# Expert tiles: rows and activations turned by VectorE in 32x32 blocks instead of by TensorE

**Trace summary.** The page is one execution under the profiler, slowest core; times in us unless marked ns, Lnnn a source line. Parts: engine busy times, 40 slices in busy tenths (PEclk is TensorE's granted clock), DMA queues, the critical chain, the costliest instruction groups (busy, mean ns, idle before and its releaser), DMA issues. The chain is left out here.

```text
span 988.2 us, 17901 instructions
## 1 busy us (share of the span) xinstructions
PE 918.3 (93%) x5592; PEld 801.5 (81%) x5593; DVE 412.5 (42%) x740; ACT 324.9 (33%) x905; POOL 489.3 (50%) x347
## 2 busy tenths in 40 slices
PE   3699997899999999999999999999979899999877
PEld 2477775799999999999999989999967687777665
DVE  6834873522222222122212212222117864973893
ACT  4324662412221222122212221222125544561483
POOL 2505770570841922918419275540005874776675
PEclk9899999799999999999999999999999999999989
DMA  9303546462452632634526355332114115113311
GB/s 339 104 27 133 199 182 259 158 209 89 151 183 80 202 122 83 217 133 154 180 80 200 125 179 183 107 108 80 70 59 153 33 55 191 42 42 99 115 44 64
DMA packets 47440, 129.24 MB, mean 131 GB/s; under 512 B 5488, under 2 KB 10608, under 8 KB 47408
## 3 DMA queue, kind: packets, MB, share of 16 engines
q1 hardware_dynamic: 22128, 64.52, 19.8%
q10 hardware_dynamic: 18000, 40.44, 11.4%
q0 software_dynamic: 7280, 23.86, 7.3%
HBM read 81.03 MB, written 29.88 MB: 112 GB/s over the span
## 5 line engine op out<-in xcount | busy, mean ns | idle before, releaser
L86 PE MATMUL bank<-whi,xTh 128*128 x624 | 218.9, 351 | 3.7 <-DVE xTl L1326 3.7
L88 PE MATMUL bank<-whi,xTl 128*128 x624 | 216.5, 347 | 0.0
L87 PE MATMUL bank<-wlo,xTh 128*128 x624 | 215.0, 345 | 0.0
L1080 POOL CAST whi<-shared 128x1536 fp32r<-128x1536 f32 (+2 forms) x49 | 67.6, 1379 | 232.5 <-PE bank L1207 181.0
L1321 DVE TENSOR_TENSOR act<-act,bank 128x384 f32<-128x384 f32 x78 | 42.9, 550 | 290.8 <-ACT act L1260 290.7
L1087 POOL TENSOR_TENSOR wlo<-shared,whi 128x1536 fp32r<-128x1536 f32 (+1 forms) x42 | 151.0, 3594 | 3.4
L1260 ACT ACTIVATE act<-bank 128x384 f32<-128x384 f32 x78 | 39.3, 504 | 282.8 <-PE bank L88 278.4
L86 PEld LDWEIGHTS bank<-whi,xTh 128*128 128x128 f32 x624 | 118.5, 190 | 5.7 <-issue 4.0
L87 PEld LDWEIGHTS bank<-wlo,xTh 128*128 128x128 f32 x624 | 118.6, 190 | 2.3
L88 PEld LDWEIGHTS bank<-whi,xTl 128*128 128x128 f32 x624 | 118.2, 189 | 0.4
L86 PE MATMUL bank<-whi,aTh 128*128 x234 | 95.4, 408 | 3.2 <-DVE aTh L1336 3.2
(11 more groups left out here) (245 smaller groups left out, 1712.1 us busy)
## 6 DMA issues: line engine op xcount, KB each, us to landing
shared<-in_experts SPq DMA_DIRECT2D x28, 768.0 KB, 4.7
actr<-act ACTq DMA_DIRECT2D x39, 448.0 KB, 3.1
shared<-in_experts SPq DMA_DIRECT2D x14, 832.0 KB, 4.5
xrow<-dispatched_rows ACTq DMA_DIRECT2D x39, 256.0 KB, 2.7
expert_rows<-ysb ACTq DMA_DIRECT2D x39, 256.0 KB, 2.0
xb<-in_x SPq DMA_DIRECT2D x4, 1024.0 KB, 8.7
first_raw<-in_experts SPq DMA_DIRECT2D x4, 768.0 KB, 8.6
res<-in_x SPq DMA_DIRECT2D x12, 256.0 KB, 4.5
```

The costliest lines, as they stand in the source:

```text
L86: nc.tensor.matmul(out, hi, rhi, start=first, stop=False)
L87: nc.tensor.matmul(out, hi, rlo, start=False, stop=False)
L88: return nc.tensor.matmul(out, lo, rhi, start=False, stop=last)
L1080: return eng.activation(dst, src, ACT.Copy) if eng is nc.scalar else eng.tensor_copy(dst, src)
```

**Starting point.**

| what | before |
|---|---|
| time, median of 3 runs | 989.27 us (988.45 to 990.86) |
| the profiled execution: time, span | 989.74 us, 988.2 us |
| busy over the span: TensorE, VectorE, ScalarE, GpSimd | 918.3, 412.5, 324.9, 489.3 us |
| busy in the expert stage, 300 to 400 us: TensorE, VectorE, ScalarE, GpSimd | 100.00, 23.41, 21.59, 43.28 us |
| granted TensorE clock, 300 to 400 us | 1.00 |
| share of the DMA engines' time, 300 to 400 us | 0.39 |

**Task.**

```
x   = inputs                                   # 2048 rows (4 x 512) of 512 features
xn  = layernorm(x)
out = x + attention(xn) + ffn(xn)

def ffn(x):                                    # 8 experts, the best 2 for each row, F = 800
    probs = softmax(x @ gate_w.T)              # top 2, weights normalised to sum 1
    h1, h3 = x @ w1[e].T, x @ w3[e].T          # 512 -> 800
    act = silu(h1) * h3
    y[e] = act @ w2[e].T                       # 800 -> 512
    return sum of the two weighted y[e]
```

**Patch.** VectorE's transpose turns blocks of 32x32 elements and leaves each block where it is. For the rows of a tile, the load from DRAM now permutes the blocks: four DMAs, one for each group of 32 partitions, each with pieces of 32 floats; one VectorE transpose of 128x512 then writes the finished turn into a PSUM bank. For the activations VectorE does 32 transposes per tile, each of which reads 32 partitions and writes 32 others: sixteen for the first half of the features (three blocks of 32 each) and sixteen for the second (four blocks each), into `aT` in SBUF. The DMA from `act` to `actr` and both groups of TensorE turns go. The short last block of the features now stands first in `act` and `aT`, and the weights are ordered to suit. The order of the work of ScalarE and VectorE within a tile changes too.

The diff, cut (semaphores and the reordering of the weights on the host are left out):

```diff
@@ -1040,24 +1040,24 @@
 
 
         whi, wlo = sb("whi", [P, 2 * WCOLS], F32R), sb("wlo", [P, 2 * WCOLS], F32R)
-        xrow = sb("xrow", [P, DM], F32R)
+        xrow = sb("xrow", [P, DM])
         xTh, xTl = sb("xTh", [P, DC, P], F32R), sb("xTl", [P, DC, P], F32R)
-        act, actr = sb("act", [P, AC * P]), sb("actr", [P, AC * P], F32R)
-
+        act = sb("act", [P, AC * P])
+
+        aT = sb("aT", [P, AC, P])
         aTh, aTl = sb("aTh", [P, AC, P], F32R), sb("aTl", [P, AC - 1, P], F32R)
         ysb = sb("ysb", [P, DM])
 
-        hA1, hA3, hB1, hB3, tA, tB, tX, yP = banks
+        hA1, hA3, hB1, hB3, xT, yP = banks[0:6]
 
...
@@ -1163,17 +1163,11 @@
         @block.tensor
         def _(pe):
             mm = nc.tensor.matmul
-            def transpose_rows(n):
-
-                pe.wait_ge(row_loaded, n * 16)
-                for c in range(DC):
-                    last = nc.tensor.transpose(tX[:, c * P:(c + 1) * P].bitcast(F32R), xrow[:, c * P:(c + 1) * P],
-                                               t["identr"][:])
-                last.then_inc(xT_done, 1)
-
             def up(n, part, base, at):
 
                 f = (FA, FB)[part]
+                if not isinstance(n, int) or n:
+                    pe.wait_ge((actA, actB)[part], n)
                 for w in range(2):
                     pe.wait_ge(lo_split, base + (2 * part + w + 1))
                     bank = ((hA1, hA3), (hB1, hB3))[part][w]
@@ -1184,16 +1178,6 @@
                                             c == 0, c == DC - 1)
                 last.then_inc((hA_done, hB_done)[part], 1)
 
-            def transpose_act(n):
-
-                pe.wait_ge(act_moved, n * 16)
-                for c in range(AC):
-                    bank, o = (tA, c * P) if c < 3 else (tB, (c - 3) * P)
-                    cols = slice(c * P, (c + 1) * P) if c < AC - 1 else slice(FF, FF + 3 * FLAST)
-                    last = nc.tensor.transpose(bank[0:cols.stop - cols.start, o:o + P].bitcast(F32R), actr[:, cols],
-                                               t["identr"][:])
-                last.then_inc(aT_done, 1)
-
             def down(n, base, at):
 
                 pe.wait_ge(lo_split, base + NPC)
@@ -1203,8 +1187,8 @@
                     pe.wait_ge(y_copied, n - 1)
                 for c in range(AC - 1):
                     w = bass.ds(at + (PIECE_AT[4] + c * DM), DM)
-                    three_passes(nc, yP[:, :], aTh[:, c, :], aTl[:, c, :], whi[:, w], wlo[:, w], c == 0, False)
-                last = mm(yP[:, :], aTh[0:3 * FLAST, AC - 1, :], whi[0:3 * FLAST, bass.ds(at + PIECE_AT[NPC - 1], DM)],
+                    three_passes(nc, yP[:, :], aTh[:, c + 1, :], aTl[:, c, :], whi[:, w], wlo[:, w], c == 0, False)
+                last = mm(yP[:, :], aTh[0:3 * FLAST, 0, :], whi[0:3 * FLAST, bass.ds(at + PIECE_AT[NPC - 1], DM)],
                           start=False, stop=True)
                 last.then_inc(y_done, 1)
 
@@ -1213,56 +1197,53 @@
                 at = pe.value_load(tile_slots[0:1, bass.ds(n, 1)], min_val=0, max_val=WCOLS)
                 return base, at
 
-            def tile(n, before=True, after=True):
+            def tile(n, before=True):
 
                 base, at = place(n)
                 pe.wait_ge(xT_hi, n + 1)
                 pe.wait_ge(xT_lo, n + 1)
                 up(n, 0, base, at)
-                if before:
-                    transpose_act(n)
                 up(n, 1, base, at)
-                if after:
-                    transpose_rows(n + 2)
                 if before:
                     down(n, *place(n - 1))
 
-            transpose_rows(1)
             tile(0, before=False)
             tile(1)
-            with pe.Fori(2, EXPERT_TILES - 1) as n:
+            with pe.Fori(2, EXPERT_TILES) as n:
                 tile(n)
-            tile(EXPERT_TILES - 1, after=False)
-            transpose_act(EXPERT_TILES)
             down(EXPERT_TILES, *place(EXPERT_TILES - 1))
 
         @block.scalar
         def _(a):
             s = nc.scalar
             def load_rows(n):
-                a.dma_start(xrow[:].bitcast(F32), xg_d[bass.ds(n * P, P), :]).then_inc(row_loaded, 16)
+                rows = xg_d[bass.ds(n * P, P), :].rearrange("(i b) (c j a) -> j b c i a", i=4, j=4, c=DC)
+                if not isinstance(n, int) or n:
+                    a.wait_ge(x_turned, n)
+                for j in range(4):
+                    a.dma_start(xrow[32 * j:32 * (j + 1), :].rearrange("b (c i a) -> b c i a", c=DC, i=4), rows[j])\
+                        .then_inc(row_loaded, 16)
 
             def hi_xT(n):
-                a.wait_ge(xT_done, n)
-                s.activation(xTh[:], tX[:].rearrange("p (c t) -> p c t", c=DC), ACT.Copy).then_inc(xT_hi, 1)
+                a.wait_ge(x_turned, n)
+                if not isinstance(n, int) or n > 1:
+                    a.wait_ge(hB_done, n - 1)
+                s.activation(xTh[:], xT[:].rearrange("p (c t) -> p c t", c=DC), ACT.Copy).then_inc(xT_hi, 1)
 
             def hi_aT(n):
-                a.wait_ge(aT_done, n)
-                s.activation(aTh[:, 0:3, :], tA[:, 0:3 * P].rearrange("p (c t) -> p c t", c=3), ACT.Copy)
-                s.activation(aTh[:, 3:AC, :], tB[:].rearrange("p (c t) -> p c t", c=4), ACT.Copy).then_inc(aT_hi, 1)
+                a.wait_ge(turnedA, n)
+                a.wait_ge(turnedB, n)
+                if not isinstance(n, int) or n > 1:
+                    a.wait_ge(y_done, n - 1)
+                s.activation(aTh[:], aT[:], ACT.Copy).then_inc(aT_hi, 1)
 
             def gate_part(n, part):
 
                 a.wait_ge((hA_done, hB_done)[part], n + 1)
                 if not isinstance(n, int) or n:
-                    a.wait_ge(act_moved, n * 16)
-                f0, f = (0, FA)[part], (FA, FB)[part]
+                    a.wait_ge((turnedA, turnedB)[part], n)
+                f0, f = (P + FB - FLAST, P - FLAST)[part], (FA, FB)[part]
                 s.activation(act[:, f0:f0 + f], (hA1, hB1)[part][:, 0:f], ACT.Silu).then_inc((siluA, siluB)[part], 1)
-
-            def move_act(n):
-                a.wait_ge(actA, n + 1)
-                a.wait_ge(actB, n + 1)
-                a.dma_start(actr[:].bitcast(F32), act[:]).then_inc(act_moved, 16)
 
             def store_y(n):
 
@@ -1274,15 +1255,14 @@
                 a.dma_start(y_d[bass.ds((n - 1) * P, P), :], ysb[:]).then_inc(y_stored, 16)
 
             def tile(n, before=True, after=True, fetch=True):
-                gate_part(n, 0)
                 if before:
                     hi_aT(n)
+                gate_part(n, 0)
                 gate_part(n, 1)
                 if after:
                     hi_xT(n + 2)
                     if fetch:
                         load_rows(n + 2)
-                move_act(n)
                 if before:
                     store_y(n)
 
@@ -1311,41 +1291,62 @@
 
                 d.wait_ge((siluA, siluB)[part], n + 1)
                 d.wait_ge((hA_done, hB_done)[part], n + 1)
-                f0, f = (0, FA)[part], (FA, FB)[part]
+                at, f0 = (P + FB - FLAST, P)[part], (0, FLAST)[part]
                 if part:
-                    f -= FLAST
                     more = [P, P // FLAST - 1, FLAST]
-                    v.tensor_tensor(act[:, FF:].rearrange("p (r c) -> p r c", c=FLAST),
-                                    act[:, FF - FLAST:FF].unsqueeze(1).to_broadcast(more),
-                                    hB3[:, f:f + FLAST].unsqueeze(1).to_broadcast(more), ALU.mult)
-                v.tensor_tensor(act[:, f0:f0 + f], act[:, f0:f0 + f], (hA3, hB3)[part][:, 0:f], ALU.mult)\
+                    v.tensor_tensor(act[:, 0:P - FLAST].rearrange("p (r c) -> p r c", c=FLAST),
+                                    act[:, P - FLAST:P].unsqueeze(1).to_broadcast(more),
+                                    hB3[:, 0:FLAST].unsqueeze(1).to_broadcast(more), ALU.mult)
+                v.tensor_tensor(act[:, at:at + FA], act[:, at:at + FA], (hA3, hB3)[part][:, f0:f0 + FA], ALU.mult)\
                     .then_inc((actA, actB)[part], 1)
+
+            def turn_x(n):
+                d.wait_ge(row_loaded, n * (4 * 16))
+                if not isinstance(n, int) or n > 1:
+                    d.wait_ge(xT_hi, n - 1)
+                    d.wait_ge(xT_lo, n - 1)
+                v.transpose(xT[:], xrow[:]).then_inc(x_turned, 1)
 
             def lo_xT(n):
                 d.wait_ge(xT_hi, n)
-                v.tensor_tensor(xTl[:], tX[:].rearrange("p (c t) -> p c t", c=DC), xTh[:].bitcast(F32),
-                                ALU.subtract).then_inc(xT_lo, 1)
+                if not isinstance(n, int) or n > 1:
+                    d.wait_ge(hB_done, n - 1)
+                v.tensor_tensor(xTl[:], xT[:].rearrange("p (c t) -> p c t", c=DC), xTh[:].bitcast(F32), ALU.subtract).then_inc(xT_lo, 1)
+
+            def turn_act(n, part):
+                d.wait_ge((actA, actB)[part], n + 1)
+                if not isinstance(n, int) or n:
```

(40 more changed lines are left out.)

**Effect.** The edit cost 7.4% of the run time.

The changed kernel took 1063.57 us (median of 4 runs, 1061.77 to 1064.36) against 989.41 us before: a ratio of 1.0741 with a 95% interval of 1.0721 to 1.0762. It is 74 us slower.

The account below looks back on a forecast made before the run. TensorE was taken to set the tile, about 14 us; removing 0.84 us a tile gave 33 us in 39 tiles, with some 3 us more possible from slower first matmuls. From 989.41 us it predicted 955 us, range 944 to 1,002.

Parts of the forecast that it names:

- VectorE's sum: VectorE's work per tile in the expert stage: 8.7 us small turns, 3.3 existing, 0.7 rows; 12.7 us against TensorE's 13.1.
- The strongest case against: On VectorE, a 32x32 turn costs say 350 ns, making 15.2 us a tile, ending near 1,033 us; slower had chance 0.22.
- The slack of the down product: In each expert-stage tile, the turned activations were to be ready some 5 us before the down product needs them.
- the chain: Path in a tile from last up product to turned activations, said to end some 5 us before the down product.
- TensorE's saving: Activation turns (0.55 us) and row turns (0.29 us) leave TensorE's queue: 0.84 us a tile, 33 us in 39 tiles.
- The row load in pieces of 128 bytes: Row DMA in 2,048 pieces: 128 an engine were estimated to take 6 to 7 us, with about 12 available.

**Why the prediction was wrong.**

**The main cause: VectorE became the engine that sets the tile; the largest item of its queue is 32 small turns, and more than half of their time is a fixed cost of each.** The kernel was forecast to gain 34 us and lost 74. In the expert stage VectorE went from 23 to 88 us busy in 100, and the mean tile from 13.99 to 15.67 us. VectorE's queue alone is 14.7 us a tile; in the tiles in which GpSimd holds part of it up, it is mostly 16.3 to 18.4. The small turns take 9.57 us of a tile: those of 96 elements start 283 ns apart, those of 128 elements 316. With the same elements turned by sixteen instructions of 224 (416 ns apart) the kernel took 998.4 us against 1063.6, so half the instructions gave back 65 us, although GpSimd still held VectorE up. The three sizes lie on one line, about 183 ns and 1.04 ns an element; 32 x 183 ns make 5.9 of the 9.57 us. The Trainium skill, "VectorE: DVE Perf Modes", section on the TRN2 errata, states a fixed cost per VectorE instruction, measured there as about 150 cycles, and advises larger tiles; the runs agree in kind, with some 183 ns from start to start for these turns.

**The step that failed is VectorE's sum.** The prediction gave VectorE 12.7 us a tile, 8.7 for the small turns, 0.7 for the rows and 3.3 for the work it had, against 13.1 for TensorE. It measured 15.67. Three terms were off by about a microsecond each, together 2.9 of the 3.0 us:
- The turns took 9.6 us. They were priced like ordinary operations of their size (254 and 289 ns), and a little overlap was expected. Busy they were 270 and 303 ns, close to that, but there was no overlap: the next one started 13 ns after the last had ended.
- A wait of 1.16 us a tile was not counted. VectorE's queue runs in order, and the low part of the activations stands right behind the last turn, with ScalarE's high part (0.95 us) between them. With the turn of the rows put into that gap, the tile without GpSimd's hold fell from 14.7 to 13.98 us and the kernel to 1046.1 us.
- The low part of the activations went from 1.39 us before to 2.24 us on average. Both operands of its subtracts now lie in SBUF, and such an operation and a GpSimd operation run one after the other; the smallest of them, 0.28 us of work, took up to 1.56 us. In all the low part took 87 us in 39 tiles, where 48 us would do without GpSimd, and the excess lies in the 16 tiles in which a GpSimd instruction ran beside it. By this count GpSimd's hold is 39 of the 72 us by which the two profiled executions differ; it costs that much because VectorE, which sets the tile, has no slack to hide it. With the turned activations in PSUM the smallest subtract took 289 ns again, but the kernel still took 1049.1 us, since the turns into PSUM were slower. The Trainium skill, "SBUF — State Buffer", section "SBUF: two separate sides", says that VectorE operations with two SBUF inputs and GpSimd operations that read SBUF take turns at a shared pair of ports, a whole instruction at a time; the trace agrees (0.28 us alone, up to 1.56 us beside GpSimd).

**The strongest case against was right in kind.** It said that VectorE's queue would outgrow TensorE's, at 350 ns a turn, and end near 1,033 us. The turns cost less than that (283 and 316 ns from start to start), but the wait and the held-up subtracts came on top. A sum that fits by 0.4 us in 13 has no room for a forgotten term, and the chance of 0.22 for slower was too low.

**The slack of the down product was smaller than said, and GpSimd's hold used it up.** The turned activations were said to be ready some 5 us before the down product. In a tile without the hold the last turn ended 3.4 us before it (757.15 to 760.54), and the low part, which comes between, 1.0 us before it; in the kernel before the low part was 2.4 us ahead. TensorE waited 24.7 us for the low part of the activations, in 14 tiles, in all of which GpSimd held that part up. Its larger wait was one that the chain leaves out: 51.4 us in 35 tiles at the start of the up products, each ending 0.3 us after VectorE's low part of the rows, which stands in VectorE's queue behind sixteen turns of the activations.

**TensorE's saving was sized rightly.** The prediction gave the turns of the rows 0.29 us a tile. With these alone moved to VectorE the mean tile was 0.26 us shorter and the kernel took 984.0 us, 0.9951 of the time before (0.9924 to 0.9979). For all the turns it gave 0.84 us, and some 0.08 more for slower first matmuls. In the kernel with sixteen turns, the tiles in which TensorE waits for nothing are 13.08 us long against 14.06 before, 0.98 less. The activations' share of that, 0.55 us forecast, was not measured alone.

**The row load in pieces of 128 bytes did no harm in the loop, and a little ahead of it.** Each of the four DMAs of 64 KB landed 2.5 us after its issue, and VectorE did not wait for rows in the loop. With the rows alone moved it did, 152 us in 37 tiles, but there it had the time. What was missed is the issue on ScalarE: four DMAs took 2.81 us in place of one of 0.40, ahead of the first weights that ScalarE splits, and again between them. ScalarE finished those splits at 187.03 us instead of 181.44. Of these 5.6 us about 1.25 are a longer wait for the first turn of rows, which now stands in VectorE's queue behind splits of its own (ScalarE waited 2.75 us for it, against 1.50 for TensorE's turn before). The last operation of the first tile's low part started 8.4 us later; 2.0 us of that are GpSimd's hold, and the late splits are most of the rest.

**What stays open.** No run takes GpSimd's hold away and leaves all else as it was. In the kernel with sixteen turns TensorE waited 31 us for the low part of the activations; without these waits its 998.4 us would be about 967, an estimate, and close to the 966 expected for it. That is a sum, not a run.

**What to carry to other kernels.**

Before moving work off the engine that sets the time, write down the whole queue of the engine that takes it, in order, with its waits for other engines in it; the sum of its operations alone is a lower bound. Count the instructions before the elements: the same turn in sixteen instructions instead of 32 was worth 65 us here. When an operand moves from PSUM to SBUF, look for GpSimd work that overlaps the VectorE operations which read it: here that was 39 of the 72 us by which the traces differ.

**What the runs showed of the hardware.**

- VectorE's turns of 32 partitions follow each other without overlap: 283, 316 and 416 ns from start to start at 96, 128 and 224 elements. A turn of 128x512 into PSUM took 727 ns. By the line through the three sizes a turn of 32x512 would take about 716 ns from start to start, an estimate, so four partition groups at once cost about as much as one.
- The turns have one input, and GpSimd did not hold them up: none of the 1,248 took more than 308 ns, with means of 270 and 303 at the two sizes. The subtract with two SBUF inputs took up to 3.39 us (128x768, 0.96 us undisturbed), and up to 4.14 us with the turn of the rows put ahead of it. The hold goes both ways: beside that subtract a GpSimd cast of 1.47 us took 2.24 in the kernel with sixteen turns.
- Writing the turned block to PSUM instead of SBUF cost 20 ns a turn (323 against 303 ns, 289 against 270).
- The packets of 128 bytes were cheaper than expected: 9.3% of sixteen engines over 1060.2 us for 89,136 packets is 18 ns a packet on average; 79,872 of them are rows. The prediction's estimate was 50 ns.
